# An FFN pipeline on Trainium2: the look-ahead into the next chunk's first two feature tiles is taken out, and the second product trails by seven tiles instead of five

**Profile.** How to read it: one execution, slowest core, us unless ns; L and a number is a source line. 1 busy time by engine, 2 the same in 40 slices (tenths; PEclk the granted TensorE clock), 3 DMA queues, 4 the chain that set the end, 5 groups by cost and what they waited for, 6 DMA issues and landing times.

```text
span 3580.4 us, 27584 instructions; the slowest of 8 cores (3561.5 to 3580.4 us)
## 1 busy us (share of the span) xinstructions
PE 2116.9 (59%) x8086; PEld 821.6 (23%) x8086; DVE 1359.7 (38%) x2500; ACT 1119.2 (31%) x1865; POOL 28.1 (1%) x104
## 2 busy tenths in 40 slices
PE   2020787777488777731656665656466656565664
PEld 2000233332133333210212222222122222221221
DVE  0036223113322311320653635626536256264462
ACT  0012000112200011321753725617437266174471
POOL 0000000000000000010000000000000000000000
PEclk9975899888789988865878877778788777786886
DMA  9956210003711000378011010010110100101101
GB/s 107 119 118 176 45 24 1 1 0 118 181 30 24 1 0 1 137 166 132 0 38 45 1 53 30 18 65 1 45 38 1 58 26 18 65 1 53 36 1 65
DMA packets 195071, 182.29 MB, mean 51 GB/s; under 512 B 156390, under 2 KB 156518, under 8 KB 193386
## 3 DMA queue, kind: packets, MB, share of 16 engines
q1 hardware_dynamic: 170540, 105.03, 11.7%
q0 software_dynamic: 5952, 33.56, 7.2%
q10 hardware_dynamic: 18432, 41.95, 3.2%
HBM read 134.36 MB, written 58.72 MB: 54 GB/s over the span
## 4 chain that ended last, share of the span: by engine, by line
PE 41%; ACT 16%; DVE 15%; issue 8%; DMA 8%; another core or an unknown queue 7%; SPq 3%; DVEq 1%; ACTq 1%; POOL 0%; POOLq 0%
PE pf L801 9%; PE pf L936 7%; PE pf L485 6%; DMA ys<-fX 5%; PE pf L627 4%; ACT yt L876 4%; PE pf L520 4%; PE pf L569 3%; PE pf L889 3%; ACT hs0f L848 2%; ACT hs1f L848 2%; SPq L262 2%; DMA xst<-xs 1%; ACT hs0f L814 1%
## 5 line engine op out<-in xcount | busy, mean ns | idle before, releaser
L801 PE MATMUL pf<-z2cm,w1b 128*128 128x512 bf16 x2048 | 617.2, 458 | 565.0 <-ACT hs0f L814 316.8
L801 PEld LDWEIGHTS pf<-z2cm,w1b 128*128 128x128 bf16 x2048 | 210.9, 110 | 946.6 <-issue 814.2
L889 PE MATMUL pf<-w2b,yt 128*128 128x512 bf16 x1024 | 335.2, 461 | 106.4 <-ACT yt L876 106.4
L936 PE MATMUL pf<-w2b,yt 128*128 128x512 bf16 x1024 | 248.1, 404 | 152.5 <-DVE fY1I L961 152.5
L485 PE MATMUL pf<-W1q,xcm 128*128 128x512 bf16 x1024 | 236.0, 384 | 45.4 <-DVE xcm L466 45.4
L845 ACT ACTIVATE hs1f<-hs1i 128x512 f32<-128x512 int32 x128 | 80.5, 629 | 462.4 <-DVE fX L966 462.2
L961 DVE CAST fY1I<-pf 128x512 int32<-128x512 f32 x64 | 44.2, 691 | 416.1 <-PE pf L945 237.0
L586 ACT ACT_TABLE_LOAD x2 | 2.6, 1283 | 623.9 <-DVE mbc L578 623.9
L889 PEld LDWEIGHTS pf<-w2b,yt 128*128 128x128 bf16 x1024 | 117.2, 117 | 306.6 <-issue 241.8
L666 PE MATMUL pf<-pwT,acm 128*128 128x512 bf16 x512 | 141.8, 427 | 60.8 <-DVE x1t L692 58.2
L936 PEld LDWEIGHTS pf<-w2b,yt 128*128 128x128 bf16 x1024 | 104.4, 102 | 296.6 <-issue 190.1
(11 more groups left out here) (124 smaller groups left out, 2497.4 us busy)
## 6 DMA issues: line engine op xcount, KB each, us to landing
xst<-xs SPq DMA_DIRECT2D x64, 512.0 KB, 3.8
x1b<-x1scr SPq DMA_DIRECT2D x64, 512.0 KB, 3.8
x1scr<-x1t ACTq DMA_DIRECT2D x32, 512.0 KB, 3.7
ys<-fX ACTq DMA_DIRECT2D x64, 256.0 KB, 3.4
x16scr<-xs POOLq DMA_DIRECT2D x2, 4096.0 KB, 61.4
z2scr<-z2t ACTq DMA_DIRECT2D x32, 256.0 KB, 2.4
w1b<-w POOLq DMA_DIRECT2D x8, 1024.0 KB, 32.1
w2b<-w POOLq DMA_DIRECT2D x8, 1024.0 KB, 76.0
```

Of the source, the lines that this page charges most:

```text
L801: t.matmul(pf[:, off:off + 512], w1b[:, j, 128 * ft:128 * (ft + 1)], z2cm[:, j, :], start=(j == 0), stop=(j == ND - 1)))
L889: t.matmul(pf[:, off2:off2 + 512], yt[:, ftw, 128 * tt:128 * (tt + 1)], w2b[:, ftw, 0:512], start=(ftw == 0), stop=False))
L936: t.matmul(pf[:, off:off + 512], yt[:, ft, 128 * tt:128 * (tt + 1)], w2b[:, ft, 512:1024], start=(ft == 0), stop=False))
```

**Old kernel.**

| | before |
|---|---|
| median of 2 runs (lowest to highest) | 3586.88 us (3575.25 to 3598.51) |
| time of the profiled execution | 3582.0 us |
| its span, slowest core (all cores) | 3580.4 us (3561.5 to 3580.4) |
| TensorE matmul busy | 2116.9 us (59%) |
| VectorE busy | 1359.7 us (38%) |
| ScalarE busy | 1119.2 us (31%) |
| first-product matmuls (L801): busy, idle ahead of them | 617.2 us, 565.0 us |
| second product, first half (L889): busy, idle ahead | 335.2 us, 106.4 us |
| second product, second half (L936): busy, idle ahead | 248.1 us, 152.5 us |

**Task.**

```
z   = layernorm(x)
h   = z @ w1 + b1                 # 1024 -> 4096
h   = round(h * 256) / 256
h   = piecewise-linear GELU(h)    # 33 breakpoints on [-4, 4]
h   = round(h * 256) / 256
out = h @ w2 + b2                 # 4096 -> 1024
x   = x + round(out * 256) / 256
```

**Patch.** The look-ahead goes: the next chunk's input is still loaded in the same place, but its tiles 0 and 1 are no longer begun there, and the loop starts at tile 0 in every chunk. The first half of the second product trails by seven tiles instead of five, so six of its groups, not four, stand behind the loop. The dictionaries become local to a chunk.

```
-                PRE = 2 if ci > 0 else 0
-                for ft in range(PRE, NF + 1):
+                for ft in range(NF + 1):
                     if ft < NF:
                         emit_h(ft)
                     if ft >= 1:
                         emit_gagb(ft - 1)
-                    if ft == PRE and PRE > 0:
-                        for k in range(PRE):
-                            emit_tail(k)
-                            emit_act2(k)
                     if ft < NF:
                         emit_t0(ft)
-                    if ft > PRE and ft >= 1:
+                    if ft >= 1:
                         emit_tail(ft - 1)
+                    if ft >= 1:
                         emit_act2(ft - 1)
                     if ft < NF:
                         emit_stage1(ft)
-                    if ft >= 5:
-                        w2_sl0_partial(ft - 5)
-                for ftw in range(NF - 4, NF):
+                    if ft >= 7:
+                        w2_sl0_partial(ft - 7)
+                for ftw in range(NF - 6, NF):
                     w2_sl0_partial(ftw)
                 v_h_last = hv[NF - 1]
                 drain[("z2cm",)] = [("cPE", v_h_last)]
                 if ci + 1 < len(chunks):
                     v_z2cm = load_z2cm(*chunks[ci + 1])
-                    wait("tensor", "dTZ", v_z2cm)
-                    for ftn in range(2):
-                        emit_h(ftn)
-                        if ftn >= 1:
-                            emit_gagb(ftn - 1)
-                        emit_t0(ftn)
-                        emit_stage1(ftn)
```

More of the change, by code:

```diff
@@ L779, in load_z2cm @@
             return vz
-        hv, t0v, rfv, gbv, t3v = {}, {}, {}, {}, {}
         chunks = [(b_, t_) for b_ in range(2) for t_ in range(4)]
@@ L791, in build_program @@
                     first_w2_wait = False
+                hv, t0v, rfv, gbv, t3v = {}, {}, {}, {}, {}
                 def emit_h(ft):
```

**Effect.** Faster: a run takes 0.95% less time than it did.

The changed kernel took 3553.31 us (median of 11 runs, 3546.75 to 3689.45) against 3584.17 us for the kernel before (median of 10, 3575.25 to 3687.23). The ratio is 0.9905, 95% interval 0.9883 to 0.9927: 0.95% faster, about 34 us. In the profiled execution of the changed kernel cores 0 to 3 were disturbed (a lower granted clock and longer spans), and the medians and upper ends of runs include such executions while ratios leave them out; so rows of after are those of core 4, also the core of the rows of before. Its span is 3547.2 us, against 3580.4 us.

A forecast was written before the change was run, and what follows sets the result against it. The ScalarE-VectorE chain was taken to set the loop's pace, 5.05 us a feature tile. At seven boundaries, 9.5 us saved less 4.8 us lost gives 33 us off 3586.88 us: 3554 us, range 3535 to 3578 us.

The forecast's parts named there:

- The drains move up by about 9.5 us a boundary: At the seven chunk boundaries, the first drain needs only the bias products, estimated 0.6 us; everything behind moves up about 9.5 us.
- The fill: After the drains, ScalarE resumes at tile 0 and needs 14.3 us to tile 3 instead of 9.5 us: 4.8 us more.
- The products of tiles 0 to 2 fit under the drains: At a chunk boundary, the three first-product groups for tiles 0 to 2 fit under the drains, as three PSUM slots are free.
- Trailing the loop by seven tiles instead of five: In the loop, where TensorE has slack, a trail of seven touches no wait, so this edit is worth about nothing.
- The way to a slower kernel: Something else holds the first drain; only 4.8 us are lost, seven times: 3621 us; slower by over 2% given 3%.
- The sum: Over the chunk boundaries: 9.5 - 4.8 = 4.7 us each, times seven 33 us, 0.9% of 3586.88 us.

**Why the prediction was right.**

The main cause: two feature tiles of the next chunk were begun ahead of the output drains, and VectorE executes in order, so the first drain's copy out of PSUM stood behind those tiles' VectorE steps while they waited for TensorE and ScalarE. Taking this look-ahead out moved the first drain from 12.46 to 2.82 us (means) after the chunk's last `yt`, the last finished input of the second product, at the seven boundaries between chunks. It gave back 4.99 us per boundary, since tiles 0 and 1 now start from nothing after the drains. The forecast was 3554 us; the kernel took 3553.31 us, ratio 0.9905 (0.9883 to 0.9927).

- **The drains move up by about 9.5 us a boundary: right.** Measured 9.64 us in the mean. The estimate in it, 0.6 us from the last group of the second product to the first drain, was 0.78 us on core 4 (2784.10 to 2784.88). That the order on VectorE by itself makes the drains late was shown by putting the bias products ahead of the look-ahead's matmuls on TensorE: the drain's data were then ready at least 10.80 us before its copy started, and the kernel was slower by 0.47%, not faster. By the Trainium skill, page "PSUM — Partial Sum Buffer", section "Engine vs sequencer instructions", the queues of ScalarE and VectorE are strictly first in, first out; these 10.80 us agree. The prediction names no second hold-up, but there was one: in the kernel before, the bias products stood behind the look-ahead's 16 matmuls and began only at 2807.47. With the 0.63 us from such products to a copy at that chunk's end (2859.84 to 2860.47), VectorE in the right order alone would have brought the copy to about 2808.1 instead of 2813.09, some 5 of the 9.5 us; this is an estimate, and no run shows it.
- **The fill, from the last drain to the next chunk's steady loop, gives back about 4.8 us: right.** From the last drain's copy to the activation of tile 3 the time went from 11.57 to 16.56 us, 4.99 us more.
- **The products of tiles 0 to 2 fit under the drains: right.** TensorE had them done and stood idle 12.71 us ahead of tile 3's on core 4.
- **Trailing the loop by seven tiles instead of five in the second product is worth nothing: right.** With that edit alone the ratio was 1.0008 (0.9998 to 1.0017), and the loop from tile 3 to the last `yt` took 150.60 us against 150.61.
- **The way to a slower kernel, drains held back by something else (a load, a lower clock in the second half) with only the fill lost: did not happen.** The first drain waited for nothing but the bias products, and the second half's matmuls took 30.68 us against 30.47.
- **The sum: right, a little high by the traces.** Forecast 4.7 us a boundary, 33 us in all; the mean over cores was 4.16 us, 29 us in all. The two terms of the sum measured 9.64 - 4.99 = 4.65 us. The rest is in the drain stretches and the second half, which the sum held constant: they were 0.48 us longer in all, and with the longer trail alone, where the first drain stayed at 12.46 us, they were 0.59 us longer. The timed gain, 34 us, has an interval of 26 to 42 us (0.73% to 1.17% of 3584.17). That the forecast met the time within 1 us is luck: its starting point, 3586.88 us from two runs, lay 2.7 us above the median of ten.

The look-ahead itself was not a mistake; its position was. With all of its work kept but its matmuls put behind the bias products, and its ScalarE and VectorE steps behind the first four drains, where these engines were idle under 30 us of matmuls, the first drain stayed at 2.82 us and the fill at 11.57 us, and the ratio to the kernel before was 0.9821 (0.9800 to 0.9842).

**What to carry to other kernels.**

Work put ahead for an idle engine should stand, in each engine's order, behind the work that frees buffers; ahead of it, a step that waits for another engine holds up what stands behind it, however ready: here a copy whose data had been there for 10.80 us. In the profile this idle time, 10.58 us, is booked on the step at the head of the queue, not on the drain that pays for it, so read from the moment at which the drain's data are ready to the drain's start, and look at what that engine did in between. Before dropping a look-ahead that costs more than it saves, move it to a stretch bound by another engine: here that nearly doubled the gain, 64 us against 34.

**What was not expected.**

TensorE's granted clock was at the lower of its two levels before the drains began, and stayed there while TensorE waited for the first four of them. In the changed kernel it was 0.50 (1.2 GHz) over the 7.70 us up to the first drain (2777.18 to 2784.88), in which each group of four matmuls had waited about 3.2 us for `yt`, and 0.50 over the 19.92 us from the last `yt` to the fourth drain, in which the matmuls were busy for 5.39 us. With the look-ahead's matmuls moved behind the bias products it was 0.68 in that stretch, with 9.82 us busy. The matmuls of the second half behind it took 30.68 and 30.66 us in the mean all the same.

The lower level has a cost, but the same one before and after the change: the last group of the second product, which the first drain waits for, took 1.86 us before and 1.87 us after, while a group of the kernel before at a granted clock of 1.00 took 1.02 us.

The four bias products took 1.88 us in the changed kernel, at the lower level; that is inside the 2.82 us to the first drain, which still came 0.85 us after they began, as the copy waits for the first of the four alone.
